# Expert outputs added to token rows in memory, slot by slot, over six batches

## The chip, the core and the metric

One core of one Trainium2 chip runs the whole kernel. The metric is the device time of one execution in microseconds (us), lower is better. Stretches and instructions are read from one execution recorded by the hardware profiler.

## The reference

Eight sequences of 512 tokens with 128 features are normalised, go through causal attention with 16 heads, and the result is gated by a mixture of experts (eight experts, each token uses two):

```python
xn = _layernorm(x, axis=-1)
s = _L0_attn_ref(xn, L0_attn_W_KQV, L0_attn_W_O)          # 16 heads of 8, rope, causal softmax
g = _silu(_L0_ffn_ref(xn, ...))                           # g = silu(xn + y)
x = x + s * g
# in _L0_ffn_ref: t = rmsnorm(xn) * norm_scale; top 2 of 8 experts by t @ gate_w + gate_b;
#   w = softmax of the two logits; y = sum over the two of w_e * (swiglu(t @ w1_e + b1_e) @ w2_e + b2_e)
```

## The kernel before

All work is laid out in one timeline of steps, 40 to a batch. `timeline()` builds it: `put(i, k, name, which)` appends an event to step k of stage i. Every engine walks the same list in order and picks out its own events, so the position of an event in the list fixes its place in each engine's queue. SyncE (SP) issues the plain DMAs, GpSimd (POOL) the indirect ones.

Stage b computes attention of batch b: in each step TensorE makes scores with keys as rows (L958), ScalarE their exponentials (L604), and beside them TensorE makes the scores of batch b+1 with queries as rows (L987), from which VectorE takes row maxima (L796 to L801). A batch's queries and keys are rotated and cut into three bf16 parts two stages ahead (`sum`, `hi`, `rest`, `mid`, `low`): ScalarE makes the copies, GpSimd the sum and the differences, except in batch 2, where VectorE does (`CUT_BY_DVE`, L347 to L353). The parts go to memory and come back in stacks `qs`, `ks`. Masks are either added by TensorE (batches 0, 6 and 7, `MASKED_BY_PE`) or set by GpSimd's selections (L522). Each group of four heads ends with products with V (`pv`), a copy (`oc`), transposes (`OT`), and a batch with `AT` and the output product `WO`.

The experts: in the prelude `route()` on VectorE finds each token's two experts and its place among rows sorted by expert. GpSimd scatters the scaled rows of `xall` to `sorted_d` with 64 indirect DMAs (`scatter`, L554), over the stage before batch 0 and batch 0 itself. The sorted rows make 72 slots of 128 rows of one expert. From batch 1 on there are 15 slots a batch: row load `xload`, weight copy `wcopy` (L665), transpose of the rows and output of the slot three places earlier in `F` (L1097, L1092), its copy out of PSUM (L672), the first products `H` and `H2` (L1104, L1040), VectorE's clamps (L862, L866), `tanh`, GpSimd's `lift` (L542, L546), VectorE's `glu`. `yout` stores a slot's outputs to `y_d`.

Combining: for each batch c, eight indirect DMAs gather the two expert outputs of each token from `y_d` (`gather`, L568), SyncE loads x, xn and s (`cload`, `sload`, L457 to L462), VectorE weights both outputs, adds them and xn (`mix` 0 to 3), ScalarE takes the tanh (`mtanh`, L680), VectorE multiplies and adds (`mix` 4 to 6) and SyncE stores (`out`, L465). Four of the eight rounds lie in batch 6, ten steps apart, the others in batch 7, nine apart. Their buffers are parts of `xall` and `third`; x, xn, s and the result have one buffer each. After the last batch the last head group's `OT`, `AT` and `WO` are followed by the last two passes and the last store.

The prelude sets the stacks to zero and rows 96 and up of `ks` to one: for the first set L508 and L510, for the second L530 and L534 in the event `clear`.

## Time and profile before

| | |
|---|---|
| median of 3 runs | 598.55 us (598.05 to 599.35) |
| profiled execution | 600.08 us, span 598.3 us |
| TensorE (PE) busy | 501.3 us, 84% of the span |
| VectorE (DVE) | 463.3 us, 77% |
| ScalarE (ACT) | 353.4 us, 59% |
| GpSimd (POOL) | 404.9 us, 68% |
| DMA | 67.02 MB moved, mean 112 GB/s |

All times count from the start of the span. In the names of rows, PE is TensorE's matmuls and PEld its weight loads, SPq SyncE's queue; `out<-in` are tensors with buffer numbers left out, so every part of `xall` is called `xall`. "busy" isn't the same as full use: matmuls are pipelined and their ends are modelled.

### The profile page before, as it was taken

The numbers are of one execution on the slowest core, as the hardware profiler recorded it, in microseconds if no ns is written. First come the engines' busy times: TensorE is split into PE (matmuls) and PEld (weight loads), VectorE is DVE, ScalarE is ACT, GpSimd is POOL, SyncE is SP. The second block draws the span as 40 slices with busy tenths as digits, with TensorE's granted clock in tenths as the row PEclk, the third lists the DMA queues.
The fourth block names the chain that finished last, engine by engine and source line by source line (L and its number), as shares of the span: only waits on it lengthen the run. The fifth ranks groups of instructions, "written<-read, shape, count | busy, mean of one in ns | idle before, by whom it ended". The sixth has DMA issues, their size and how long they took to land.

```text
span 598.3 us, 11950 instructions
## 1 busy us (share of the span) xinstructions
PE 501.3 (84%) x4010; PEld 327.2 (55%) x4010; DVE 463.3 (77%) x1199; ACT 353.4 (59%) x679; POOL 404.9 (68%) x513
## 2 busy tenths in 40 slices
PE   0490777878599999999999999999999996888965
PEld 0270222533276667767786777767776664444532
DVE  7939897688467979789887889789886985798562
ACT  0245010564475878677785877687876865456761
POOL 9349287777446966588665967597666867777740
PEclk9975755998789999999999999999999999899996
DMA  9957718316231244215331334216321435354651
GB/s 281 338 183 163 210 44 183 116 50 179 71 70 41 87 99 92 69 29 142 73 82 40 104 95 89 58 28 163 77 65 36 121 79 135 101 160 142 187 145 52
DMA packets 71815, 67.02 MB, mean 112 GB/s; under 512 B 9499, under 2 KB 63387, under 8 KB 69659
## 3 DMA queue, kind: packets, MB, share of 16 engines
q1 hardware_dynamic: 67659, 57.87, 36.3%
q0 software_dynamic: 4096, 8.40, 4.9%
q8 instruction: 32, 0.52, 0.4%
q14 instruction: 28, 0.23, 0.1%
HBM read 37.78 MB, written 28.45 MB: 111 GB/s over the span
## 4 chain that ended last, share of the span: by engine, by line
PE 50%; POOL 18%; DVE 10%; issue 9%; DMA 8%; ACT 2%; SPq 2%; ACTq 0%; DVEq 0%; POOLq 0%
POOL sorted_d L554 10%; PE bank L1032 9%; PE bank L987 7%; PE bank L958 6%; PE bank L1104 6%; PE bank L1092 5%; PE bank L1040 4%; PE bank L1061 4%; PE bank L996 3%; DMA xs<-sorted_d 3%; DMA xall<-xn_d 2%; PE bank L1082 2%; PE bank L1097 1%; DVE xall L721 1%; PE bank L1074 1%
## 5 line engine op out<-in xcount | busy, mean ns | idle before, releaser
L604 ACT ACTIVATE probs<-bank 128x512 f32<-128x512 f32 x320 | 188.8, 602 | 102.1 <-PE bank L968 62.6
L987 PE MATMUL bank<-ks,qs 96*128 96x512 bf16 (+3 forms) x512 | 131.9, 320 | 34.4 <-DVE expert L788 11.5
L542 POOL TENSOR_SCALAR lin<-lin,xall 128x128 f32<-128x128 f32 x144 | 90.4, 638 | 86.0 <-DVE lin L866 85.9
L958 PE MATMUL bank<-qs,ks 128*128 128x512 bf16 (+3 forms) x512 | 122.1, 303 | 4.2 <-ACT probs L604 2.9
L798 DVE TENSOR_REDUCE rowmax<-bank 128x1 f32<-128x512 f32 x128 | 87.9, 687 | 33.1 <-PE bank L996 32.6
L987 PEld LDWEIGHTS bank<-ks,qs 96*128 96x128 bf16 x512 | 46.0, 101 | 80.9 <-issue 27.9
L1032 PE MATMUL bank<-probs,vs 128*16 128x512 f32 (+3 forms) x1024 | 85.9, 456 | 0.7 <-ACT probs L604 0.7
L996 PE MATMUL bank<-mask,identb 128*128 128x256 bf16 (+1 forms) x320 | 85.7, 268 | 0.0
L800 DVE TENSOR_REDUCE rowmax<-bank 128x1 f32<-128x384 f32 x128 | 70.7, 552 | 11.7 <-PE bank L996 11.3
L554 POOL DMA_INDIRECT sorted_d<-xall,index x64 | 63.1, 986 | 19.1 <-issue 19.1
L665 ACT COPY xall<-weights 128x840 f32 x72 | 64.2, 891 | 6.7 <-DMA sorted_d<-xall,index 6.0
L522 POOL TENSOR_SCALAR_AFFINE_SELECT probs<-probs 128x384 f32<-128x384 f32 (+1 forms) x120 | 56.1, 499 | 9.4 <-ACT probs L604 9.4
L958 PEld LDWEIGHTS bank<-qs,ks 128*128 128x128 bf16 x512 | 45.2, 99 | 25.3 <-ACT probs L604 5.4
L796 DVE TENSOR_REDUCE rowmax<-bank 128x2 f32<-128x512 f32 x64 | 43.9, 685 | 18.2 <-PE bank L996 18.1
L568 POOL DMA_INDIRECT xall<-y_d,index x48 | 47.3, 985 | 14.5 <-issue 14.2
L546 POOL TENSOR_TENSOR lin<-lin,glu 128x256 f32<-128x256 f32 x72 | 52.7, 732 | 6.0
L1032 PEld LDWEIGHTS bank<-probs,vs 128*16 128x16 f32 x1024 | 24.1, 98 | 51.6 <-issue 45.6
L1104 PE MATMUL bank<-slot,xall 128*128 128x128 f32 x288 | 47.5, 288 | 5.4 <-issue 3.5
L866 DVE TENSOR_SCALAR lin<-bank,xall 128x128 f32<-128x128 f32 x144 | 52.0, 403 | 0.0
L672 ACT COPY slot<-bank 128x256 f32<-128x256 f32 (+1 forms) x75 | 27.5, 367 | 38.8 <-PE bank L1097 35.9
L1104 PEld LDWEIGHTS bank<-slot,xall 128*128 128x128 f32 x288 | 39.9, 192 | 17.1 <-issue 11.0
L1092 PE MATMUL bank<-xall,lin 128*128 128x128 f32 x288 | 45.7, 281 | 0.5
(165 smaller groups left out, 893.4 us busy)
## 6 DMA issues: line engine op xcount, KB each, us to landing
parts_d<-parts SPq DMA_DIRECT2D x8, 768.0 KB
ks<-parts_d SPq DMA_DIRECT2D x96, 64.0 KB
sorted_d<-probs SPq DMA_DIRECT2D x4, 1152.0 KB, 8.6
xs<-sorted_d SPq DMA_DIRECT2D x72, 64.0 KB, 2.2
y_d<-slot SPq DMA_DIRECT2D x72, 64.0 KB, 1.5
xall<-in_x SPq DMA_DIRECT2D x16, 256.0 KB, 4.3
xp<-xnT_d SPq DMA_DIRECT2D x14, 256.0 KB, 4.9
qs<-parts_d SPq DMA_DIRECT2D x16, 192.0 KB
```

Of the source, the lines that this page charges most:

```text
L542: nc.gpsimd.tensor_scalar(lin[:, a % HBUF, at], lin[:, a % HBUF, at], chosen[:, a % WBUF, LIN_B + c:LIN_B + c + 1], None, ALU.add).then_in ...
L554: nc.gpsimd.indirect_dma_start(out=sorted_d, out_offset=bass.IndirectOffsetOnAxis(ap=index[:, s, t:t + 1], axis=0), in_=xall[:, t, :], in_ ...
L604: nc.scalar.activation(dst, src, ACT.Exp, scale=float(DH) ** -0.5).then_inc(exp_done, 1)
L665: nc.scalar.copy(chosen[:, a % WBUF, :], src).then_inc(weights_chosen, 1)
L798: ins = v.tensor_reduce(rowmax[:, 3, hd:hd + 1], src, AX.X, ALU.max)
L800: v.tensor_reduce(rowmax[:, 2, hd:hd + 1], src[:, 0:384], AX.X, ALU.max)
L958: ins = nc.tensor.matmul(out[:, col:col + w], ks[par][:, h, P * kt:P * (kt + 1)], qs[par][:, h, P * kt:S], start=(n == 0 or not by_pe), st ...
L987: nc.tensor.matmul(out[:, col:col + w], qs[par][0:MROW, h, P * qt:P * (qt + 1)], ks[par][0:MROW, h, 0:w], start=(n == 0), stop=False, skip ...
L996: nc.tensor.matmul(dst, identb[:, :], m, start=False, stop=True, skip_group_check=True).then_inc(s_ready, 1)
L1032: ins = nc.tensor.matmul(bank[32 * c:32 * c + VC, PV_BANK, P * kt:S], vs[:, kt, HG * g + c, :], probs[:, g % 2, c, PT_AT[kt]:PT_AT[kt] + w ...
L1092: nc.tensor.matmul(dst[:, Y_AT], hid[:, a % HBUF, P * c:P * (c + 1)], w[:, W2_AT + D * c:W2_AT + D * (c + 1)], start=(c == 0), stop=False)
L1104: nc.tensor.matmul(dst[:, P * c:P * (c + 1)], w[:, P * c:P * (c + 1)], slot[:, a % FBUF, X_AT], start=True, stop=True)
```

## The change

- The rows of `xall`, `xs` and `sorted_d` get two more columns: the token's number and the weight of the expert for it. The zero rows of `sorted_d` are written from one row `pad_row`, whose token numbers point behind the real rows.
- The first 32 scatters carry the first expert's rows. Then GpSimd waits for all of them, copies the second weights into the column and sends the other 32. The weights are computed within `route()`.
- ScalarE copies a slot's output out of PSUM scaled by the weight column. `yadd` (GpSimd) adds the 128 rows to the rows of `xn_d` by an accumulating indirect DMA, each after the one before it has landed. `yout`, `y_d` and the gathers go.
- The slots are spread over 236 steps from batch 1 on, one in 3.15 steps, up to batch 6.
- Combining is wholly in batch 7 and behind it, a round each five steps: load xn (with both expert outputs in it), x and s into one of two sets of buffers, tanh, three passes, store.
- `CUT_BY_DVE` is batches 2 to 7, `MASKED_BY_PE` batches 0 and 6.
- Both `ks` are filled whole with ones, both `qs` with zeros, all in the prelude.

```diff
-IN_6 = 4
-SPACING = 9
+FFN_STEPS = 236
+MIX_AT, MIX_EVERY = 8, 5
...
-XBUF, FBUF, HBUF, WBUF = 6, 3, LAG, LAG + 1
-CUT_BY_DVE = (2,)
-MASKED_BY_PE = (0, 6, 7)
+XBUF, FBUF, HBUF, WBUF = 8, 3, LAG, LAG + 1
+CUT_BY_DVE = (2, 3, 4, 5, 6, 7)
+MASKED_BY_PE = (0, 6)
...
     for n in range(NF + LAG):
-        i, k = 1 + n // SLOTS, (n % SLOTS) * STEPS // SLOTS
+        k = STEPS + n * FFN_STEPS // (NF + LAG)
...
         if n >= LAG:
-            put(i, k + 1, "yout", n)
+            put(0, k + 2, "yadd", n)
 
     for c in range(B):
-        i, k = (6, 10 * c) if c < IN_6 else (7, SPACING * (c - IN_6))
-        for r in range(2 * NQ):
-            put(i, k + r, "gather", (c, r))
-        put(i, k + 8, "cload", c)
-        for m, d in enumerate((9, 10, 11, 12, 15)):
-            put(i, k + d, "mix", (c, m))
-        put(i, k + 14, "mtanh", c)
-
-        late = k + 16 if c < B - 1 else (8 - i) * STEPS + 13
+        k = MIX_AT + MIX_EVERY * c
+        put(7, k, "cload", c)
         if c < B - 1:
-            put(i, k + 8, "sload", c)
-        put(i, late, "mix", (c, 5))
-        put(i, late + 1, "mix", (c, 6))
-        put(i, late + 2, "out", c)
+            put(7, k, "sload", c)
+        put(7, k + 3, "mtanh", c)
+        late = k + 4 if c < B - 1 else STEPS + 13
+        put(7, k + 4, "mix", (c, 0))
+        put(7, late, "mix", (c, 1))
+        put(7, late, "mix", (c, 2))
+        put(7, late + 1, "out", c)
...
             sp.wait_ge(zeroed, 1)
-            z_d = sorted_d.rearrange("(p q r) d -> q p (r d)", p=P, q=4)
+            z_d = sorted_d.rearrange("(q n p) d -> q p n d", p=P, q=4)
             for q in range(4):
-                sp.dma_start(z_d[q], zero).then_inc(zero_rows, 16)
+                sp.dma_start(z_d[q], pad_row[:, :].unsqueeze(1).to_broadcast([P, NF // 4, RW])).then_inc(zero_rows, 16)
...
-                        atleast(sp, ready["F"], a - XBUF + 1)
+                        atleast(sp, y_added, 16 * (a - XBUF + 1))
                         sp.dma_start(xs[:, a % XBUF, :], sorted_d[a * P:(a + 1) * P, :]).then_inc(xs_in[a % XBUF], 16)
...
                     elif name == "cload":
 
-                        atleast(sp, mix_step, MIX * a)
-                        sp.dma_start(x_c, x_rows[a]).then_inc(c_in, 16)
-                        sp.dma_start(xn_c, xn_rows[a]).then_inc(c_in, 16)
+                        sp.wait_ge(y_added, 16 * NF)
+                        atleast(sp, mix_step, MIX * (a - 1))
+                        atleast(sp, out_done, 16 * (a - 1))
+                        sp.dma_start(y_c[a % 2], xn_rows[a]).then_inc(c_in[a % 2], 16)
+                        sp.dma_start(x_c[a % 2], x_rows[a]).then_inc(c_in[a % 2], 16)
                     elif name == "sload":
-                        atleast(sp, mix_step, MIX * a)
                         sp.wait_ge(s_out, 16 * (a + 1))
-                        sp.dma_start(s_c, s_rows[a]).then_inc(s_in, 16)
+                        sp.dma_start(s_c[a % 2], s_rows[a]).then_inc(c_in[a % 2], 16)
                     elif name == "out":
                         sp.wait_ge(mix_step, MIX * (a + 1))
-                        sp.dma_start(out_rows[a], t_c).then_inc(out_done, 16)
+                        sp.dma_start(out_rows[a], x_c[a % 2]).then_inc(out_done, 16)
...
-            for t in (ks[0], qs[0]):
-                nc.gpsimd.memset(t[:, :, :].bitcast(F32), 0.0).then_inc(stacks_made[0], 1)
-            pool.wait_ge(stacks_made[0], 2)
-            nc.gpsimd.memset(ks[0][MROW:P, :, :], 1.0).then_inc(stacks_made[0], 1)
-            pool.wait_ge(stacks_made[0], STACK_SETS[0])
+            for par in range(2):
+                nc.gpsimd.memset(ks[par][:, :, :].bitcast(F32), BF16_ONES).then_inc(stacks_made[par], 1)
+                nc.gpsimd.memset(qs[par][:, :, :].bitcast(F32), 0.0).then_inc(stacks_made[par], 1)
...
-                        s, t = a % 2, a // 2
+                            pool.wait_ge(consts_made, CONSTS)
+                        s, t = divmod(a, NT)
                         pool.wait_ge(rows_scaled, t + 1)
+                        if a == NT:
+
+                            pool.wait_ge(scattered, 16 * NT)
+                            nc.gpsimd.tensor_copy(xall[:, :, WEIGHT], wts[:, 1, :]).then_inc(second_weights, 1)
+                            pool.wait_ge(second_weights, 1)
...
+                    elif name == "yadd":
+
+                        n = a - LAG
+                        pool.wait_ge(slot_copied, slot_copies(a))
+                        if n == 0:
+                            pool.wait_ge(xn_out, 16 * B)
+                        atleast(pool, y_added, 16 * n)
                         nc.gpsimd.indirect_dma_start(
...
+                            out=xn_d, out_offset=bass.IndirectOffsetOnAxis(
+                                ap=xs[:, n % XBUF, TOKEN:TOKEN + 1].bitcast(U32), axis=0),
+                            in_=slot[:, a % FBUF, Y_AT], in_offset=None, compute_op=ALU.add).then_inc(y_added, 16)
...
-                        cols = slot_columns(a)
-                        nc.scalar.copy(slot[:, a % FBUF, cols], ring_bank((name, a))[:, cols]).then_inc(slot_copied, 1)
+                        atleast(act, y_added, 16 * (a - FBUF - LAG + 1))
+                        src = ring_bank((name, a))
+                        if a < NF:
+                            nc.scalar.copy(slot[:, a % FBUF, X_AT], src[:, X_AT]).then_inc(slot_copied, 1)
+                        if a >= LAG:
+                            n = a - LAG
+                            nc.scalar.mul(slot[:, a % FBUF, Y_AT], src[:, Y_AT],
+                                          xs[:, n % XBUF, WEIGHT:WEIGHT + 1]).then_inc(slot_copied, 1)
...
                     elif name == "mtanh":
-                        act.wait_ge(mix_step, MIX * a + 4)
-                        nc.scalar.activation(y_in[a % YBUF][1], y_in[a % YBUF][0], ACT.Tanh, scale=0.5).then_inc(mix_tanh, 1)
+                        act.wait_ge(c_in[a % 2], c_loads(a))
+                        atleast(act, mix_step, MIX * (a - 1))
+                        nc.scalar.activation(th_c[a % 2], y_c[a % 2], ACT.Tanh, scale=0.5).then_inc(mix_tanh, 1)
...
+                dve.wait_ge(e2_done, 1)
+                link(v.tensor_scalar(p1, e2, 1.0, None, ALU.add))
+                link(v.reciprocal(p1, p1))
+                link(v.tensor_scalar(wts[:, 0, :], p1, 0.5, None, ALU.mult))
+                link(v.tensor_tensor(wts[:, 1, :], wts[:, 0, :], e2, ALU.mult))
+                link(v.tensor_copy(xall[:, :, WEIGHT], wts[:, 0, :]))
...
+                        y, x = y_c[c % 2], x_c[c % 2]
+                        if m == 0:
                             dve.wait_ge(mix_tanh, c + 1)
-                            ins = v.scalar_tensor_tensor(y1, y2, 1.0, y1, ALU.add, ALU.mult)
+                            ins = v.scalar_tensor_tensor(y, th_c[c % 2], 1.0, y, ALU.add, ALU.mult)
```

## Rows read from the trace of the kernel before

**Rows 1.** Table of stretches, batches 1 and 4 to 7; busy us and clock.

```profile
161.70:229.80 68.10, 65.72 (x541) 46.80 (x542) 51.75 (x138) 49.02 (x96) 43.03 (x65) 0.95 0.33 77
362.20:428.20 66.00, 64.90 (x561) 47.30 (x560) 55.57 (x153) 49.80 (x97) 47.31 (x73) 1.00 0.32 80
428.20:491.20 63.00, 61.65 (x536) 44.20 (x535) 53.26 (x144) 45.72 (x91) 44.11 (x67) 1.00 0.30 78
491.20:546.20 55.00, 44.68 (x381) 24.46 (x380) 42.33 (x94) 30.02 (x53) 40.67 (x44) 0.94 0.47 128
546.20:583.00 36.80, 29.16 (x272) 15.46 (x270) 23.84 (x45) 26.30 (x51) 24.72 (x24) 0.98 0.61 169
```

**Rows 2.** Chain that ended last, from 545: start us, us, what.

```profile
554.26 0.40 SPq L465
...
554.70 0.51 SPq L457
555.25 5.09 DMA xall<-xn_d
...
561.16 0.64 ACT xall L680
563.35 0.70 DVE xall L922
564.07 0.37 SPq L457
564.49 3.34 DMA xall<-xn_d
571.54 0.37 SPq L457
571.97 5.54 DMA xall<-xn_d
589.86 0.27 DVE recip L884
```

**Rows 3.** DMA issues: tensors, queue, count, KB each, median us to landing.

```profile
xall<-in_x SPq DMA_DIRECT2D x16, 256.0 KB, 4.3
out<-xall SPq DMA_DIRECT2D x8, 256.0 KB, 2.6
xall<-s_d SPq DMA_DIRECT2D x7, 256.0 KB, 5.0
```

**Rows 4.** Groups by line and shape: count, busy us, mean ns, idle before.

```profile
L554 POOL DMA_INDIRECT sorted_d<-xall,index x64 | 63.1, 986 | 19.1 <-issue 19.1
L542 POOL TENSOR_SCALAR lin<-lin,xall 128x128 f32<-128x128 f32 x144 | 90.4, 638 | 86.0 <-DVE lin L866 85.9
L546 POOL TENSOR_TENSOR lin<-lin,glu 128x256 f32<-128x256 f32 x72 | 52.7, 732 | 6.0
L347 DVE TENSOR_TENSOR qk<-qk,qk_sin 128x1024 f32<-128x1024 f32 x1 | 1.2, 1215 | 0.0
L642 ACT ACTIVATE xall<-xall,rr 128x128 f32<-128x128 f32 x32 | 9.4, 386 | 0.0
```

**Rows 5.** Timeline of the start and of the scatters: start us, us, instruction.

```profile
13.30 6.49 DVE L703 TENSOR_SCALAR va<-mv 128x32 f32<-128x32 f32 x1
12.83 6.92 POOL L510 MEMSET ks<- 32x8192 bf16 x1
56.59 3.02 DVE L782 CAST index<-slot 128x32 uint32<-128x32 f32 x1
60.56 0.18 DVE L782 CAST index<-slot 128x32 uint32<-128x32 f32 x1
72.62 1.18 POOL L554 DMA_INDIRECT sorted_d<-xall,index  x1 [0.18 <-issue]
158.00 0.95 POOL L554 DMA_INDIRECT sorted_d<-xall,index  x1 [0.30 <-issue]
161.17 0.89 ACT L665 COPY xall<-weights 128x840 f32 x1 [5.96 <-DMA sorted_d<-xall,index]
```

145 lines of the change are left out of this document (51 added, 94 removed).

## The prediction

> **What bounds the kernel now.** I read first the table of stretches, one for each batch [rows 1]. Batches 1 to 5 (three alike, one is shown) each carry 15 expert slots and take 63 to 68 us with TensorE busy for all but 1 to 2.5 us: TensorE bounds them, with VectorE at 84% (55.57 of 66.00), ScalarE at 75% and GpSimd at 72%. Batch 6 has no slots: 55.0 us, TensorE idle for 10.3 of them, waits on gathers and combining among them. Batch 7 takes 36.8 us and the tail to 598.3 another 15.3. Next, the chain of work that ended last [rows 2]: between 554 and 572 it isn't matrix work but a loop. SyncE issues the loads of one batch's rows, they land, VectorE adds, ScalarE takes the tanh, VectorE does three more passes, and only then SyncE goes on to the next loads: 554.70, 564.07, 571.54, so 9.37 and 7.47 us a round. Last, the start [rows 5] and the group sizes and landings [rows 3, 4].
>
> **The work at the end, part by part.** The change moves all eight combining rounds into batch 7 and behind it, five steps apart. It makes a round cheaper (no gathers, no weighting; three passes of 0.69 us instead of seven) and gives it two sets of buffers. What decides is the order on SyncE. `out` of round c is put at step 13+5c, `cload` of round c+1 at the same step and after it. SyncE walks the list in order, and `out` waits for the three passes of its round. So loads c+1 are issued only when round c is mixed: the second set of buffers never has a load in flight beside the mixing. And `mtanh`, which now waits directly for the three loads of its round, stands in ScalarE's queue ahead of the next five exponentials. Queued behind that wait are the exponentials, behind them the products with V and the transposes on TensorE, and the copies.
>
> One round after the change, from the end of one mixing to the end of the next:
> - issue of `out` and of the loads up to the third: out to first load 0.44, first to second 0.55, and once more some 0.6 for the third: 1.6 us [rows 2].
> - landing of the third load after its issue: 5.0 us median now [rows 3], beside gathers that disappear. Two ends: 2.6 us, the median of a 256 KB store, and 5.5 us, the longest load piece of the chain (5.54; the others are 5.09 and 3.34) [rows 2]. I take 4.3 us, the median of the 256 KB x loads [rows 3], since gathers go and three loads and a store still share the queue.
> - tanh to the end of the mixing: 561.16 to 564.07, 2.9 us [rows 2].
> - together 1.6 + 4.3 + 2.9 = 8.8, with hand-overs 8.9 us; ends 7.2 and 10.1.
>
> Five steps of batch 7 take now 36.8/40 x 5 = 4.6 us, so ScalarE waits some 4 us in each round. The tail from the start of batch 7: ScalarE is at step 11 after 10.1 us, the first load about there or 1 us later, mixing 0 ends at some 14.3; six more rounds, 53.4; round 7 has two loads and only its first pass before the transposed outputs of the last head group, which VectorE has queued behind it: 0.4 + 4.3 + 0.8 + 0.7 = 6.2. From the reciprocal of that head group to the end is a fixed chain: 589.86 to 598.3, 8.4 us [rows 2]. Sum 82.3 us, against 598.3 - 546.2 = 52.1 now: **+30.2 us**.
>
> The Trainium skill, DMA: Bandwidth & Descriptors, section Anatomy of one DMA, puts a transfer at about 2.0 us plus its bytes over 436 GB/s. A store and three loads of 256 KB in a row would by that land 4.4 us (an estimate) after the first issue, not 5.9, each round would take about 7.4 us, and the result would be some 9 us lower; it would still be above the time before.
>
> **The slots in six batches.** A slot's cost on TensorE comes from two stretches: batch 5 has three first halves of a slot (transpose and four products) fewer than batch 4 and is 66.0 - 63.0 = 3.0 us shorter [rows 1], so a first half is 1.0 us; the second half has five of the first's nine matmul instructions or so, 0.5 us. Batches 1 to 5 lose 9 first halves and 11 second ones (13, 13, 13, 12, 13 slots): 9 + 5.5 = **-14.5 us**. Batch 6 gets the same 14.5 us, over 10.3 us of idle TensorE of which 1 to 2 stay idle: 55.0 + 14.5 - 8.9 = 60.6; from the other side, batch 4 without its slots (22.5) and without projections (the stretch of steps that holds them, some 4 us) plus masks (3) is 42.5, with the slots 57. I take 58.5, **+3.5 us**.
>
> What must stay hidden in these batches:
> - VectorE gets sum, rest and low of batches 3 to 7: 3 x 1.2 = 3.7 us a batch [rows 4], and loses 2.3 slots x 1.8 = 4.1. Same work in 62.5 us rather than 65.9: 88% busy. Its cover is thinner, above all in steps 10 to 20, where projections are multiplied too.
> - ScalarE's copy of a slot (0.376 us) becomes a copy and a scaled copy: 0.27 + 0.39 = 0.66 [rows 4], +0.28 x 12.7 = 3.6 us a batch. At 75% busy it costs nothing, and behind a late copy waits the H product of the same slot two steps on.
> - GpSimd loses the cuts and gains an indirect DMA per slot, priced as the scatter, 0.99 + 0.30 [rows 4]: per slot 2 x 0.64 + 0.73 + 1.29 = 3.3 us of a slot period of 3.15 steps, 4.9 us. With the selections it's busy for 83%.
> - `yadd` n waits for landing n-1. The trace shows no accumulating transfer. Its nearest rows: the last scatter, issued at 158.00, was waited for till 161.17 minus 0.1, so 2 to 3.1 us from issue to landing; while stacks load, a 256 KB load takes 5.5 us. Reading and writing the row may add; it can't land earlier than a scatter. I take 3 to 4 us, up to 6 while stacks load, twice a batch. Up to 4.9 us it costs nothing. Behind a GpSimd that waits stand lifts and selections, behind these VectorE's `glu` and TensorE's product with V.
> For the thinner covers together I put **+4 us**, ends 0 and +15. That SyncE no longer issues 72 stores, and TensorE masks one batch less, is worth nothing where these don't bound.
>
> **The start.** VectorE's tensor_scalar at L703 took 6.49 us, and ended with GpSimd's memset of 6.92 us beside it (12.83 to 19.75); the index cast at L782 took 3.02 us where its twin takes 0.18, and ended, at 59.6, with the other such memset [rows 5]. Both memsets go: four of 3.5 us stand at the start (till about 18.6), none beside the routing. L703 gains 1.3 to 2.7 us, L782 2.8. Against that, five small VectorE steps enter the routing (of the cast's 128x32 size, a fifth of a us each, the reciprocal more: 1.3 us with gaps; the exponential they read is made while the ranks are computed). So the first scatter is issued 2.8 to 4.2 us earlier. But its 64 scatters are one unbroken chain on GpSimd, 72.62 to 158.96, and batch 1's first weight copy waits for its end (5.96 us) [rows 5]. In its middle a drain comes in: the 32nd landing, 2.2 to 3.1 us, and a small copy. Net **-1.0 us**, between -1.7 and +2. The zero rows are now written in 520-byte pieces instead of 9216-byte ones; that lengthens their landings; their cover is that nothing before the scatters reads them and that the first stretch's loads wait behind the routing, and if the cover goes it is 1 to 2 us at the start, inside the bound on the other side.
>
> The Trainium skill, SBUF — State Buffer, section SBUF: two separate sides, calls the port pair of VectorE and GpSimd an exclusive lock, held for a whole instruction. By it VectorE gets in between two of the four memsets and the gain is the larger end, 2.7 us; if GpSimd kept the pair from one to the next, the smaller.
>
> **Sum.** -1.0 - 14.5 + 3.5 + 4 + 30.2 = +22.2 us. The profiled execution has a span of 598.3 and took 600.08; the median of the three runs is 598.55. I add the difference to the median: **620.8 us**, slower by 3.7%.
>
> **Rivals.**
> - *The rounds don't pace the end* (faster). If a round took no longer than its five steps, the tail would stay at 52.1 and the time be 598.55 - 8 = 590.5. The point from which it decides: the tail may reach 60.1 us, that is rounds of (60.1 - 28.9)/6 = 5.2 us. For it: gathers are gone, and the 3.34 us piece of the chain shows a short load. Against it: 2.9 us of tanh and passes and 1.6 of issue leave 0.7 us for a landing. Chance 0.05.
> - *All ends low*: round 7.2 us, no loss in the covers, start and batch 6 at their best: 620.8 - 11.9 - 4 - 0.7 - 1.5 = about 603, and no change if all of it is better by another 0.6%. The no-change part has a chance of 0.02.
> - *The covers are gone* (the spreading doesn't do what it says): VectorE with the cuts, or GpSimd with its waits, bounds batches 1 to 5 and these keep about 65 us: 620.8 + 12 = 633. For it: VectorE near 88%, GpSimd 83% with a wait in the middle. Against it: both idle in long pieces now. Chance 0.13.
> - *The accumulating DMA is the bound*: from 4.9 us a landing, each further us costs 72 us; at 6 us it is some 695. For it: nothing of its kind is in the trace. Against it: scatter landings. Chance 0.05.
> - *The forecast*, 606 to 632: 0.75.
>
> **Chances and range.** A difference under 0.2% (1.2 us) can't be told from none. Faster 0.05, same 0.02, slower 0.93. Forecast and lost covers together hold 0.88 and reach from 606 to 633, with rounds of 10.1 us beside lost covers to 641; leaving out the outermost parts the range is 606 to 640.
>
> **What would show it.** Right: in the chain that ended last, rounds of 8 to 10 us between SyncE's first loads, ScalarE waiting for the xn, x and s loads before each tanh, TensorE nearly idle behind, and its clock at the lower level there; batches 2 to 4 of about 62.5 us, batch 6 of 57 to 61. Wrong: rounds under 6 us; GpSimd waiting for its own DMA in most slots; batches 2 to 4 at 65 us or more.

## Result and the profile after

The changed kernel took 681.47 us, median of 4 runs (677.25 to 683.38), the kernel before 598.3 us (594.10 to 599.35): ratio 1.140, 95% interval [1.135, 1.145]. Forecast were 620.8 us and a range of 606 to 640. The sign was right and the size was not: the change costs 83 us where the sum had 22. Of the six runs of e10 below, the two more than 1.5% above its fastest are in a slower state and left out of its median.

The table of stretches of the kernel after, for batches 1, 3, 5, 6 and for batch 7 with the tail, answers to [rows 1]. Columns: stretch and length in us, busy us and instructions of TensorE, its weight loads, VectorE, ScalarE and GpSimd, granted clock, DMA share, GB/s.

```profile
164.10:233.60 69.50, 60.47 (x507) 43.20 (x515) 53.68 (x132) 48.49 (x101) 49.90 (x64) 0.97 0.37 72
315.50:393.30 77.80, 63.38 (x520) 44.97 (x528) 57.74 (x144) 49.30 (x104) 58.43 (x76) 0.93 0.36 67
...
470.90:546.70 75.80, 61.77 (x519) 43.75 (x525) 58.46 (x145) 48.85 (x104) 58.80 (x75) 0.95 0.35 64
546.70:604.00 57.30, 55.15 (x504) 38.76 (x511) 45.13 (x120) 41.50 (x87) 39.36 (x44) 1.00 0.31 48
604.00:681.60 77.60, 38.08 (x275) 16.55 (x279) 20.37 (x40) 30.00 (x59) 13.36 (x24) 0.73 0.39 109
```

Batches 3 and 5 have fewer instructions on TensorE than before and are 12 to 13 us longer than the kernel before needed (66.00, shown for batch 4 as one of three alike, and 63.00 in [rows 1]). TensorE, which was busy for all but 1 us of a batch, now stands still for 14 us of it, and its clock is no longer 1.00. Batch 6 came out as forecast (57.30 us for 58.5).

Below, a batch begins at the start of its first exponential in ScalarE's timeline. All times are of the profiled execution of each kernel, in us; the experiments are told further down.

| kernel | ahead of batch 0 | batch 0 | batches 1 to 5 | batch 6 | batch 7 and tail | span |
|---|---|---|---|---|---|---|
| before | 100.5 | 61.5 | 329.4 | 55.0 | 51.8 | 598.3 |
| after | 100.5 | 63.5 | 382.6 | 57.3 | 77.6 | 681.6 |
| e1_no_add | 103.6 | 63.8 | 344.1 | 57.5 | 78.5 | 647.5 |
| e2_plain | 102.9 | 63.5 | 352.1 | 55.8 | 78.0 | 652.1 |
| e3_own_rows | 104.1 | 64.6 | 347.3 | 57.9 | 78.4 | 652.4 |
| e4_loads_ahead | 102.5 | 63.5 | 385.2 | 56.7 | 58.6 | 666.5 |
| e5_masks_pe | 100.7 | 63.4 | 355.4 | 57.2 | 79.4 | 656.1 |
| e6_cuts_on_pool | 99.5 | 63.6 | 387.5 | 56.4 | 78.5 | 685.5 |
| e7_no_add_cuts_pool | 101.3 | 63.4 | 338.8 | 56.0 | 78.8 | 638.2 |
| e8_xload_early | 101.0 | 69.5 | 379.6 | 57.8 | 78.4 | 686.4 |
| e9_no_add_xload_early | 104.1 | 69.3 | 320.4 | 55.7 | 78.2 | 627.8 |
| e10_three_mends | 102.2 | 69.1 | 360.3 | 58.6 | 59.3 | 649.5 |
| e14_own_rows_mends | 100.2 | 70.3 | 333.5 | 55.6 | 58.7 | 618.2 |
| e15_plain_mends | 100.0 | 69.6 | 338.3 | 56.6 | 58.9 | 623.3 |
| e11_before_ones | 91.7 | 61.6 | 330.2 | 55.6 | 50.1 | 589.2 |
| e12_fills_apart | 100.1 | 63.4 | 382.3 | 56.8 | 78.3 | 680.8 |
| e13_zeros_later | 107.4 | 63.8 | 379.3 | 56.4 | 78.1 | 685.1 |
| e16_wide_zeros | 90.5 | 67.5 | 377.8 | 58.7 | 78.2 | 672.8 |
| e17_all_mends | 93.9 | 69.3 | 361.6 | 58.3 | 58.4 | 641.4 |

Of the 83.3 us between the first two rows, 53.2 lie in batches 1 to 5, 25.8 in the tail, 4.3 in batches 0 and 6, none ahead of batch 0. Each row is one profiled execution: e1, e2 and e4 have the same instructions ahead of batch 0 as the kernel after and start it 2.0 to 3.1 us later, so a difference of some 3 us in that column says nothing.

**Where a batch loses its time.** The chain of work that ended last, in batch 3 of the kernel after (start us, us, what):

```profile
366.38 8.79 DMA xn_d<-slot,xs
...
375.90 1.62 POOL xn_d L554
377.52 1.38 POOL probs L510 x3
...
378.94 2.33 PE bank L1008 x16
```

One accumulating store is issued at 366.38, 1.7 us after SyncE began to issue the nine loads of the stacks, and takes 8.79 us to land. GpSimd stands before the next one until 375.90. Queued behind it are the selections of the probabilities, and behind those TensorE's product with V. In SyncE's own timeline the slot loads are queued behind the same stack loads (start us, us, count):

```profile
364.64 1.05 SPq L421 DMA_DIRECT2D qs<-parts_d  x3
365.73 2.03 SPq L421 DMA_DIRECT2D ks<-parts_d  x6
367.80 0.82 SPq L439 DMA_DIRECT2D xs<-sorted_d  x2
```

The table of stretches, cut into pieces of 4 us there, shows the price on TensorE:

```profile
366.00:370.00 4.00, 3.51 (x31) 2.89 (x28) 3.96 (x13) 3.88 (x10) 3.54 (x4) 1.00 0.83 133
370.00:374.00 4.00, 0.00 (x0) 0.00 (x0) 1.08 (x3) 0.37 (x2) 0.05 (x1) 0.96 0.76 121
374.00:378.00 4.00, 2.08 (x8) 1.14 (x9) 1.17 (x2) 1.18 (x4) 2.10 (x4) 0.50 0.25 69
378.00:382.00 4.00, 3.06 (x19) 1.27 (x20) 0.70 (x3) 1.44 (x2) 3.75 (x7) 0.50 0.26 33
382.00:386.00 4.00, 4.00 (x34) 2.94 (x36) 2.50 (x7) 1.77 (x5) 1.33 (x2) 0.76 0.20 20
```

Nothing ran on TensorE for 6 us (it waited for the slot's rows until 375.41, then for the selections until 378.94), and from 374 to about 384 the granted clock was at its lower level, 1.2 GHz: an idle stretch is paid for twice. Batches 1 to 5 have five such stops with this one, of 2.9 to 8.3 us, and beside them 34 us at the lower clock.

Three waits of the whole span, from the table of waits (engine, line, what it waited for: us, times, longest), tell the same chain; none of the three is among the twelve longest of the kernel before:

```profile
POOL xn_d L554 <- DMA xn_d<-slot,xs: 40.6, 14, 5.9
PE bank L1008 <- POOL probs L510: 40.1, 16, 8.3
...
DVE lin L865 <- POOL lin L530: 30.6, 19, 5.0
```

**The tail** went as forecast. In its chain a round reads, from store to store:

```profile
616.30 0.38 SPq L455
616.72 0.51 SPq L448
617.27 0.55 SPq L449
617.87 3.86 DMA xall<-s_d
621.75 0.64 ACT xall L670
622.41 0.70 DVE xall L886
623.13 0.70 DVE xall L895
623.86 0.70 DVE xall L898
624.58 0.38 SPq L455
```

From store to store the six full rounds take 8.1 to 9.0 us, 8.45 on average (616.30 to 667.00), each made of issue, a landing of 3.7 to 4.6, the tanh and three passes; the forecast round was 8.9.

### The profile page after: what moved, and what is told of

The parts are those of the page before. It is cut to its first block, busy times and chain, and to the rows that moved or that the text cites. A ratio compares the mean times of both kernels' runs of the same rounds, so it can differ in the third digit from the quotient of the medians.

```text
span 681.6 us, 11858 instructions
## 1 busy us (share of the span) xinstructions
PE 502.6 (74%) x3914; PEld 329.0 (48%) x3970; DVE 467.3 (69%) x1183; ACT 367.0 (54%) x748; POOL 436.0 (64%) x531
## 3 DMA queue, kind: packets, MB, share of 16 engines
q0 software_dynamic: 12416, 8.99, 9.9%
## 4 chain that ended last, share of the span: by engine, by line
PE 25%; POOL 24%; DMA 17%; DVE 15%; issue 12%; ACT 3%; SPq 3%; ACTq 0%; another core or an unknown queue 0%; POOLq 0%; DVEq 0%
POOL sorted_d L544 9%; DMA xn_d<-slot,xs 8%; PE bank L1008 7%; POOL xn_d L554 5%; DMA xall<-s_d 4%; POOL lin L526 3%; POOL probs L510 3%; PE bank L963 3%; PE bank L1037 3%; PE bank L934 2%; PE bank L1080 2%; DMA xs<-sorted_d 2%; PE bank L1016 2%; POOL lin L530 2%; PE bank L1068 2%
## 5 line engine op out<-in xcount | busy, mean ns | idle before, releaser
L554 POOL DMA_INDIRECT xn_d<-slot,xs x72 | 121.8, 1691 | 67.6 <-DMA xn_d<-slot,xs 40.6
L526 POOL TENSOR_SCALAR lin<-lin,xall 128x128 f32<-128x128 f32 x144 | 118.0, 1002 | 36.5 <-DVE lin L855 36.1
L794 DVE TENSOR_REDUCE rowmax<-bank 128x1 f32<-128x512 f32 x128 | 87.7, 685 | 57.8 <-PE bank L972 57.2
L1008 PE MATMUL bank<-probs,vs 128*16 128x512 f32 (+3 forms) x1024 | 92.4, 485 | 40.2 <-POOL probs L510 40.1
L510 POOL TENSOR_SCALAR_AFFINE_SELECT probs<-probs 128x384 f32<-128x384 f32 x144 | 80.7, 753 | 48.0 <-ACT probs L589 47.9
L934 PE MATMUL bank<-qs,ks 128*128 128x384 bf16 (+3 forms) x456 | 102.6, 299 | 10.4 <-ACT probs L589 9.4
L796 DVE TENSOR_REDUCE rowmax<-bank 128x1 f32<-128x384 f32 x128 | 70.6, 551 | 7.5 <-PE bank L972 7.0
L934 PEld LDWEIGHTS bank<-qs,ks 128*128 128x128 bf16 x512 | 45.4, 100 | 34.4 <-ACT probs L589 15.3
L530 POOL TENSOR_TENSOR lin<-lin,glu 128x256 f32<-128x256 f32 x72 | 54.3, 754 | 6.0
L865 DVE SCALAR_TENSOR_TENSOR lin<-tanh_g,lin 128x256 f32<-128x256 f32 x72 | 34.0, 473 | 30.7 <-POOL lin L530 30.6
L792 DVE TENSOR_REDUCE rowmax<-bank 128x2 f32<-128x512 f32 x64 | 43.9, 685 | 14.5 <-PE bank L972 14.2
L1080 PEld LDWEIGHTS bank<-slot,xall 128*128 128x128 f32 x288 | 41.8, 197 | 8.9 <-issue 6.3
## 6 DMA issues: line engine op xcount, KB each, us to landing
sorted_d<-pad_row SPq DMA_DIRECT2D x4, 1170.0 KB, 15.3
```

What stands on the lines that cost most here:

```text
L510: nc.gpsimd.affine_select(out=blk, in_=blk, compare_op=ALU.is_ge, fill=0.0, base=0, pattern=[[0, blk.shape[1]], [1, P]], channel_multiplie ...
L526: nc.gpsimd.tensor_scalar(lin[:, a % HBUF, at], lin[:, a % HBUF, at], chosen[:, a % WBUF, LIN_B + c:LIN_B + c + 1], None, ALU.add).then_in ...
L554: nc.gpsimd.indirect_dma_start(out=xn_d, out_offset=bass.IndirectOffsetOnAxis(ap=xs[:, n % XBUF, TOKEN:TOKEN + 1].bitcast(U32), axis=0), i ...
L794: ins = v.tensor_reduce(rowmax[:, 3, hd:hd + 1], src, AX.X, ALU.max)
L796: v.tensor_reduce(rowmax[:, 2, hd:hd + 1], src[:, 0:384], AX.X, ALU.max)
L934: ins = nc.tensor.matmul(out[:, col:col + w], ks[par][:, h, P * kt:P * (kt + 1)], qs[par][:, h, P * kt:S], start=(n == 0 or not by_pe), st ...
```

## Experiments

### What in the adding costs the batches: e1, e2, e3

e1 leaves the additions to memory out (the output holds only the normalised rows where the sums should be), e2 stores without adding (the last slot of a token wins), e3 adds into rows of its own per slot (nothing is summed by token) and waits for none before it. e1 and e3, and with them e7, e9 and e14, change one thing more: SyncE may load rows into a slot's buffer when the output of that slot is copied, and no longer waits until its add has landed.

```
e1  -  nc.gpsimd.indirect_dma_start(out=xn_d, ..., compute_op=ALU.add).then_inc(y_added, 16)
e2  -  ..., in_offset=None, compute_op=ALU.add).then_inc(y_added, 16)
    +  ..., in_offset=None).then_inc(y_added, 16)
e3  -  atleast(pool, y_added, 16 * n)
    -  out=xn_d, ... ap=xs[:, n % XBUF, TOKEN:TOKEN + 1].bitcast(U32) ... then_inc(y_added, 16)
    +  out=y_d,  ... ap=own[:, n:n + 1] ...                            then_inc(y_out[a % FBUF], 16)
```

> The 72 accumulating indirect DMAs of GpSimd and every wait for them are left out (so the expert outputs never reach the rows of xn, and the result lacks them). Batch 3 takes 77.8 us in the changed kernel, 65.9 before. If the DMAs are to blame, by their issue or by the wait for the one before (theories issue and wait), batch 3 falls to 62 to 64 us and the whole to about 615 us. If VectorE's cuts bound these batches (theory cuts), batch 3 stays at 75 or more.

> The same DMAs write the rows instead of adding to them, with the same waits (the result is not the sum). Theory issue: a plain one takes 0.99 us to issue instead of 1.7, GpSimd has room again and batch 3 is about 66 us. Theory wait: landing after 2.2 instead of 3.3 us, but still 5 to 8 while stacks load: batch 3 at 72 to 75. Theory cuts: no change, 77.

> The DMAs add as before, but to rows of their own in another tensor, so none waits for the one before (the expert outputs don't reach xn's rows, and the result lacks them). Theory wait: batch 3 falls to 64 to 67 us, the whole to about 630. Theory issue: batch 3 stays at 76 or more, since GpSimd's time is the same. Theory cuts: no change.

Measured: e1 650.92 us, ratio to before 1.082 [1.070, 1.094]; e2 656.20, 1.091 [1.077, 1.104]; e3 652.44, 1.084 [1.073, 1.097]. Without the adds batches 1 to 5 lose 38.5 us; with plain stores still one at a time they lose 30.5, with adds that don't wait for each other 35.3. e3 keeps GpSimd's time for 72 accumulating stores, and its batches 1 to 5 are only 3.2 us longer than e1's: that time by itself costs little, and the waiting costs most. e2 shortens both that time and each landing, so it can't tell them apart. Batch 3, for which the expectations had ranges, took 70.6 us in e1 (62 to 64 expected), 73.9 in e2 (72 to 75 by the theory of the wait) and 74.1 in e3 (64 to 67 by that theory), and the whole of e1 and e3 came out 36 and 22 us above the expected 615 and 630. Something besides the adds is left, and e9 finds it. GpSimd's groups by line and shape (count, busy us, mean ns, idle before), first of the kernel after, then of e2:

```profile
L554 POOL DMA_INDIRECT xn_d<-slot,xs x72 | 121.8, 1691 | 67.6 <-DMA xn_d<-slot,xs 40.6 <-ACT slot L660 11.7 <-issue 10.2
L526 POOL TENSOR_SCALAR lin<-lin,xall 128x128 f32<-128x128 f32 x144 | 118.0, 1002 | 36.5 <-DVE lin L855 36.1
```

```profile
L526 POOL TENSOR_SCALAR lin<-lin,xall 128x128 f32<-128x128 f32 x144 | 94.8, 664 | 52.4 <-DVE lin L855 51.3
L554 POOL DMA_INDIRECT xn_d<-slot,xs x72 | 81.3, 1129 | 53.1 <-DMA xn_d<-slot,xs 28.6 <-ACT slot L660 11.4 <-issue 8.6
```

An accumulating store holds GpSimd for 1.69 us, a plain one 1.13. The operation behind it starts after 1.1 us in both kernels, but ends half a microsecond later when the store accumulates (1002 and 664 ns for the same tensor_scalar), so it is read from start to start and not from the duration alone. From issue to landing the store takes 3.35 us in the median and 4.18 on average in the kernel after, 2.55 and 3.30 in e2; 11 of 72 landings are over 6 us (the longest 9.1), and all of them lie beside stack loads. The next add starts 0.7 us after a landing that it waits for.

The Trainium skill, DMA: Bandwidth & Descriptors, section Queues, rings and completion order, says that a DMA engine takes turns between the queues that have work for it, a packet at a time, so an indirect store and the stack loads share the same engines. The trace agrees as far as it shows: the DMA engines were busy for 0.83 and 0.76 of the first two stretches of 4 us in the landing of 8.79 us. Its section Rules for kernel authors says that an accumulating transfer must wait for the one before if both touch the same bytes, as another write in between is lost; no run here shows the loss, and the mends below keep that wait wherever sums are wanted.

### Who was late: e5, e6, e8

```
e5  MASKED_BY_PE = (0, 6)  ->  tuple(range(B))
e6  CUT_BY_DVE = (2, 3, 4, 5, 6, 7)  ->  (2,)
e8  XLOAD_AHEAD = 5  ->  12
```

> The changed kernel with the masks of the probabilities put on TensorE in every batch, so that GpSimd has no selections at all (in the changed kernel they take 94.5 us of it in batches 1 to 5 and 7, 15.7 us a batch). What is added on TensorE is 40 mask matmuls a batch of 0.24 to 0.29 us, about 10 us. Theory 'GpSimd and its one-at-a-time chain of adds is late, and TensorE waits for its selections' (40.1 us of waits for selections): the selections leave that queue, GpSimd is free for the adds, and batches 2 to 5 come down from 78 to where TensorE with its 10 us more stands, 72 to 75; in all 660 to 672 us. Rival 'VectorE with its cuts is the limit': nothing of VectorE's work changes, batches stay at 78 or grow as TensorE gets 10 us more: 680 to 700 us. Rival 'the chain of adds itself, issue to landing, is the period': batches stay at 76 to 78.

> The changed kernel with the three cuts (sum, rest, low) of batches 3 to 7 back on GpSimd, as they were before. GpSimd gets three instructions of 2.1 to 2.3 us a batch more, VectorE three of about 1.2 us less. Theory 'GpSimd is late': batches 2 to 5 grow by 4 to 7 us each, 697 to 710 us in all. Rival 'the cuts made VectorE the limit': batches come down by 3 to 5 us each, 661 to 670 us.

> The changed kernel with each slot's load of sorted rows issued 12 steps ahead of its use in place of 5 (the buffers allow it: eight of them, of which the one is free some 17 steps ahead). In the changed kernel TensorE waited 11.8 us in batch 3 for such loads, queued behind the stacks' loads. Theory 'late loads are part of it': the waits go, batches 3 to 5 lose 3 to 8 us each, in all 660 to 672 us. Rival 'GpSimd would be late just the same': what TensorE no longer waits for a load it waits for selections; within 4 us of the changed kernel's 681.

Measured: e5 655.51 us, 1.097 [1.088, 1.107]; e6 689.05, 1.154 [1.146, 1.161]; e8 684.26, 1.146 [1.130, 1.161]. With the selections off GpSimd, batches 1 to 5 lose 27.2 us although TensorE gets their masks: what was queued behind the waiting add was the cost. The cuts on VectorE were not it: back on GpSimd they make the batches 4.9 us longer. That is less than the 16 to 28 that the expectation had for a GpSimd that is late, and fits a GpSimd whose trouble is when it is held and not how much it does. Early slot loads alone give 3.0 us in these batches and cost 6.0 in batch 0, where SyncE now stands 7 steps sooner before the last scatter's landing, with other work behind it. TensorE's waits for rows are gone in e8, those for selections are not. The expectation overlooked one thing: a slot's buffer also holds the token numbers that its add reads, so it comes free when that add lands. `yadd` of the slot eight earlier stands 13 or 14 steps ahead of a slot's first use, and a load 12 steps ahead must wait for its landing. SyncE stands so 59 times for 263.2 us in e8, and 27 times for 59.3 us in the kernel after.

### What was left without adds: e7, e9

```
e7  e1, and  CUT_BY_DVE = (2, 3, 4, 5, 6, 7)  ->  (2,)
e9  e1, and  XLOAD_AHEAD = 5  ->  12
```

> As e1_no_add (the weighted additions to memory are left out), and the cuts of batches 3 to 7 back on GpSimd. In e1_no_add batches 3 to 5 still took 68 to 71 us where the prediction had 62.5. Theory 'VectorE with the cuts costs the rest': batches 3 to 5 come to 62 to 65, in all 625 to 635 us. Rival 'it is late loads of sorted rows (25.6 us of waits of TensorE in e1_no_add) or the spacing of the slots': batches 3 to 5 stay at 67 to 71, in all 643 to 652 us.

> As e1_no_add (the weighted additions to memory are left out), and each slot's load of sorted rows issued 12 steps ahead of its use in place of 5. Open is why batches 3 to 5 of e1_no_add still took 68 to 71 us at a granted clock of 0.95 to 0.98, where batches of the kernel before took 66 at 1.00 with more slots in each. Theory 'late loads': each of TensorE's waits of some 5 us for sorted rows is followed by a stretch at 1.2 GHz; with the loads early both go, and batches 3 to 5 take 62 to 65 us at 0.99 to 1.00, the span 628 to 637. Rival 'VectorE or ScalarE with its two copies a slot is the limit': batches 3 to 5 stay at 67 to 71, span 643 to 650.

Measured: e7 640.38 us, 1.072 [1.069, 1.075]; e9 630.69, 1.054 [1.047, 1.062]. In e1 batch 3 took 70.6 us and in e7 72.8, so the cuts are not the cause there. Over batches 1 to 5 e7 is 5.3 us shorter than e1, 4.6 of them in batch 1, so that the cuts cost VectorE nothing at all is not shown. In e9 it took 63.9; its row of the table of stretches:

```profile
302.80:366.70 63.90, 60.76 (x529) 43.54 (x529) 55.97 (x144) 48.92 (x103) 38.23 (x63) 1.00 0.33 68
```

Of e1, for the same batch, the table of waits has

```profile
PE bank L1065 <- DMA xs<-sorted_d: 4.9, 1, 4.9
```

and a clock of 0.95. One wait of 5 us for rows queued behind the stack loads, and the slower stretch behind it, make the 6.7 us. With adds gone early loads give 23.7 us (344.1 to 320.4), with adds in place 3.0. Together the two causes account for 382.6 - 320.4 = 62.2 us. Of these the adds alone, with the loads early (e8), keep 59.2 and the late loads alone (e1) 23.7: they overlap. How much of e8's small gain is such overlap and how much SyncE's standing for the adds is not separated. 320.4 is near what was forecast for these batches (329.4 - 14.5 + 4 = 318.9).

### The mends together, and the chain taken out: e10, e14, e15

```
e10 = e5 and e8 and e4
e14 = e3 with the same three,  e15 = e2 with the same three
```

> The changed kernel with what the runs so far point to, together: no selections on GpSimd (masks on TensorE in every batch), the slots' loads 12 steps ahead, the loads of the last stage three steps earlier in SyncE's queue. Theory: the mends add up, 681 - 26 (selections) - 15 to 19 (loads of the last stage), and a further 0 to 12 from the early slot loads, which had nothing to give while selections were late: 624 to 642 us. Rival: TensorE is now full (10 us more of masks in each batch), so the early loads find nothing: 640 to 650. By neither does it come under the kernel before: adding by memory costs GpSimd 1.7 us a slot that the store through SyncE did not.

> e10_three_mends (masks on TensorE in every batch, slots' loads 12 steps ahead, last stage's loads three steps earlier), and the accumulating stores go to rows of their own, none waiting for the one before (the sums by token are so left out). In e10 TensorE is busy for 65 to 66 us of batches of 71 to 74. Theory 'the one-at-a-time chain is what is left' (in e10, 48 of 71 adds start 0.7 us after the landing of the one before): batches 2 to 5 take 66 to 68.5 us, span 620 to 632. Rival 'GpSimd's own time for an accumulating store (1.65 us, and the operations behind it slowed from 0.66 to 0.97 us) is what is left': batches stay at 70 to 74, span 640 to 650.

> e10_three_mends with plain stores in place of accumulating ones (same rows, still one after the other; the last slot of a token wins, so the sums are left out). A plain store holds GpSimd 1.07 us in place of 1.62 and lands after 2.6 us in place of 3.4. Theory 'the chain is what is left': a period of at least 3.3 us in place of 4.1 leaves shorter runs of catching up, batches 2 to 5 at 67 to 70, span 624 to 636. Rival 'the waits come from the landings of 6 to 8 us beside the stack loads, which a plain store has too': 70 to 73, span 638 to 648.

Measured: e10 652.4 us (655.21 over all six runs, from 647.24 to 659.59), a ratio of 1.092 (the recorded interval, [1.094, 1.107], lies a little higher): above both ranges of the expectation (its profiled span, 649.5, is in the second), and only 3 us under e5, though its tail is 20.1 us shorter than e5's. By the two profiles the early loads give much of that back: batch 0 is 5.7 us longer than in e5 and batches 1 to 5 4.9. e14 619.82, 1.036 [1.032, 1.041]; e15 625.55, 1.046 [1.041, 1.051]. Batch 2 of e10 and batch 3 of e14, from the table of stretches:

```profile
240.30:314.20 73.90, 66.35 (x567) 47.22 (x565) 55.68 (x144) 49.51 (x104) 46.26 (x52) 0.95 0.39 68
```

```profile
308.00:374.00 66.00, 64.19 (x570) 45.85 (x572) 56.03 (x145) 49.32 (x103) 48.46 (x53) 1.00 0.44 77
```

With the same work on every compute engine, and accumulating stores that hold GpSimd just as long, e14 takes 26.8 us less in batches 1 to 5 (360.3 and 333.5), and TensorE is full again. That is the price of waiting for landed adds, GpSimd's wait for the one before and SyncE's for its buffers taken together, as e14 takes out both. The second is not free: in e10 SyncE stands for adds 59 times, 243.5 us in all, and in batch 5 the load of the rows to be projected is queued behind two slot loads that do so; TensorE then waited 4.14 us for it, to 479.08:

```profile
470.99 5.16 SPq L439 DMA_DIRECT2D xs<-sorted_d  x2
476.19 0.43 SPq L386 DMA_DIRECT2D xp<-xnT_d  x1
```

In batch 2 it is GpSimd that is late: it waited 5.77 us for a landing, to 251.78, and behind the lift queued there VectorE's `glu` came late and TensorE stood for 5.06 us. In e10 47 of the 71 intervals between adds are catching up: the next starts within 0.85 us of the landing, 4.0 us after the one before at best, where an add comes every 5.6 us on average. After a landing of 7 to 8.7 us the chain needs several slots to be in time again. Plain stores (e15: at best 2.97 us), with every wait left in, catch up faster and give 22.0 of the 26.8 us. They also hold GpSimd for less time, which by e1 and e3 is worth little, so it is the length of the chain that costs.

### The tail: e4

```
-        put(7, k, "cload", c)
+        put(7, k - 3, "cload", c)
-            put(7, k, "sload", c)
+            put(7, k - 3, "sload", c)
```

> Loads of a combining round three steps earlier, so ahead of the store of the round before in SyncE's list. If the order on SyncE sets the end, a round shrinks from 8.5 to 5.5 to 6 us (the store's landing 2.6, issue 1.6, landing 4.3 and mixing 2.9 over two rounds) and the whole loses 18 to 22 us. If ScalarE or the DMAs set it, it loses under 5.

Measured: 669.15 us, 1.112 [1.102, 1.123]; the tail fell by 19.0 us, from 77.6 to 58.6, as the theory had it. The whole fell by 15.1 us in the profiled executions, where the start and batches 1 to 5 came out 2.0 and 2.6 us longer, and by 12.3 in the medians: less than the 18 to 22 expected. SyncE's timeline of e4 (start us, us) has a round's loads ahead of the store of the round before:

```profile
628.88 0.36 SPq L448 DMA_DIRECT2D xall<-xn_d  x1
629.28 0.51 SPq L449 DMA_DIRECT2D xall<-in_x  x1
629.83 0.51 SPq L452 DMA_DIRECT2D xall<-s_d  x1
630.88 0.38 SPq L455 DMA_DIRECT2D out<-xall  x1
```

Stores now follow each other after 5.0 to 6.2 us. That the order of SyncE's list, and not the amount of work, set the tail is shown.

### The start: e11, e12, e13, e16, e17

e11 is the kernel before with one part of the change alone: the key stacks get their ones with the one fill that they have anyway, and the second fill of 32 rows goes.

```
e11 -  nc.gpsimd.memset(t[:, :, :].bitcast(F32), 0.0)      # ks and qs, both pairs
    +  nc.gpsimd.memset(t[:, :, :].bitcast(F32), fill)     # BF16_ONES for ks, 0.0 for qs
    -  nc.gpsimd.memset(ks[0][MROW:P, :, :], 1.0) ...; nc.gpsimd.memset(ks[1][MROW:P, :, :], 1.0) ...
e12 = after, the fills of ks[1], qs[1] moved back into "clear"
e13 = e12, the four zero-row writes moved behind the eight stores of xn
e16 = e12, and
    -  z_d = sorted_d.rearrange("(q n p) d -> q p n d", p=P, q=4); pad_row broadcast 18 times
    +  z_d = sorted_d.rearrange("(q p r) d -> q p (r d)", p=P, q=4); pad_rows [P, 18 * RW]
e17 = e16 and e10
```

> The kernel before with one part of the change alone: the key stacks are filled with ones by their one fill, and the second fill of 32 rows with ones (6.92 us on GpSimd for the first pair of stacks) is left out. Theory of the prediction: 1 to 3 us off the start, 595.5 to 597.5 where before stands at 598.5. Rival (as in the changed kernel, where the stack loads and scatters came no earlier): within 0.5 us of before.

> The changed kernel with the two fills of the second pair of stacks back at their place before (ahead of the fill of the value tiles, after the first cuts), still one fill of ones. In the changed kernel four fills of 3.5 us stand back to back on GpSimd from 4.43 to 18.29 us, and VectorE's first short operation on the variances takes 4.68 us until their end; in the kernel before plus this part alone (e11) rows are normalised from 16.4 us in place of 20.7, and batch 0 starts at 91.7 us in place of 100.5. Theory 'the back-to-back fills took the gain of the start': rows are normalised 4 us earlier and batch 0 starts at 94 to 97 us, 4 to 7 us off the 681.5. Rival 'the zero rows in pieces of 520 bytes hold SyncE's queue (13.90 us of issue) and the DMA engines, and with them the store of the rows, the transposed rows, the parts and the stack loads': batch 0 starts at 99 to 101 us just the same.

> As e12_fills_apart, and the four writes of zero rows stand behind the eight stores of normalised rows in SyncE's queue in place of ahead of them. Theory 'the zero rows' writes delay the start': the stores of normalised rows go out from 17 to 29 us; what is behind the zero rows now, the transposed rows and the parts, comes no earlier than before, so batch 0 starts at 95 to 101 us: no gain, or a loss, as 13.9 us of issue are moved and not removed. Rival 'the engines were full, and moving relieves them': batch 0 starts at 90 to 94.

> As e12_fills_apart, and the zero rows with their token column are laid out 18 to a partition (as they were before, without the columns), so that each of the four writes goes in pieces of 9.4 KB in place of 520 bytes; empty rows then point at 2304 rows behind the tokens' in place of 128. In e12 VectorE's path came 4 us earlier, yet SyncE was in the four writes until 26.5 us and in the stores of rows until 40.2, and batch 0 started at 100.1 us. Theory 'the pieces of 520 bytes held SyncE's queue and the engines': the four are issued in 3 to 4 us, the parts go out at 39 to 41 in place of 45.7, batch 0 starts at 91 to 95, span 671 to 677. Rival 'the wider rows of the scatters or the routing's five more operations hold it': 98 to 101, span 679 to 683.

> All mends together, with the sums by token as the change has them: e10_three_mends and e16_wide_zeros. The theory gives e10's span less the start's 8 us, 638 to 645 in all; the chain of adds stays, so batches 1 to 5 stay at 69 to 74, and the kernel before (598) stays ahead by some 40 us. A rival that the start's gain is given back later, as GpSimd's scatters and the adds are what follow: 646 to 652.

Measured: e11 589.47 us (6 runs), 0.985 [0.979, 0.990], so 1.0 to 2.1% faster than the kernel before; e12 681.50, 1.140 [1.133, 1.146]; e13 688.42, 1.151 [1.143, 1.159]; e16 674.33, 1.124 [1.114, 1.133]; e17 642.24, 1.071 [1.062, 1.080].

e11 starts batch 0 at 91.7 us in place of 100.5 and keeps it to the end: some three times the larger end of what was expected. Why the changed kernel has none of that is told by VectorE's and SyncE's timelines. After, then e11 (the first short operation on the variances, after the 32 aggregations; the same that took 6.49 us in [rows 5]):

```profile
13.65 4.68 DVE L693 TENSOR_SCALAR va<-mv 128x32 f32<-128x32 f32 x1
...
14.79 3.50 POOL L499 MEMSET qs<- 128x4096 f32 x1
```

```profile
13.94 0.18 DVE L699 TENSOR_SCALAR va<-mv 128x32 f32<-128x32 f32 x1
```

And SyncE, after, e12 and e16 (zero rows, stores of xn, parts, first stack loads):

```profile
11.61 13.90 SPq L367 DMA_DIRECT2D sorted_d<-pad_row  x4
25.55 13.19 SPq L371 DMA_DIRECT2D xn_d<-xall  x8
...
44.41 0.65 SPq L405 DMA_DIRECT2D parts_d<-parts  x1
50.23 1.08 SPq L421 DMA_DIRECT2D qs<-parts_d  x3
```

```profile
12.15 14.31 SPq L367 DMA_DIRECT2D sorted_d<-pad_row  x4
...
45.69 0.65 SPq L405 DMA_DIRECT2D parts_d<-parts  x1
50.96 1.09 SPq L421 DMA_DIRECT2D qs<-parts_d  x3
```

```profile
11.69 3.15 SPq L367 DMA_DIRECT2D sorted_d<-probs  x4
17.36 12.21 SPq L371 DMA_DIRECT2D xn_d<-xall  x8
...
38.40 0.37 SPq L405 DMA_DIRECT2D parts_d<-parts  x1
42.15 1.08 SPq L421 DMA_DIRECT2D qs<-parts_d  x3
```

Two things took the gain, one behind the other. GpSimd's four fills stand back to back from 4.43 to 18.29 us. VectorE's statistics and aggregations ran beside the first three, but its tensor_scalar, begun at 13.65 in the third, ended only with the fourth (18.33 us). With them apart (e12) VectorE's chain is 4 us earlier and nothing comes of it, because SyncE is still in its queue: it needs 13.9 us to issue four writes in pieces of 520 bytes, and 3.15 for the same rows in pieces of 9.4 KB. e16 takes both away and starts batch 0 at 90.5. Whether it is SyncE's time to issue the small pieces or their landing (15.3 us in the median, and 8.9) that holds the start is not separated. Moving the small pieces behind the stores (e13) makes it 107.4, outside both ranges of its expectation. Of the 9.6 us of e16 against e12, batch 1 keeps 5.5, as it starts behind the last scatter; at the end 8.0 are left, since batches 1 to 5 are 4.5 us shorter in e16, which no run explains. e17 keeps as much, 641.4 against e10's 649.5, inside the 638 to 645 expected.

## Why the prediction was right or wrong

- **Tail: right.** +25.8 us for +30.2. The round was summed at 8.9 and measured 8.45; the landing of the third load was taken at 4.3 and measured 3.7 to 4.6. By the estimate from the Trainium skill (DMA: Bandwidth & Descriptors, section Anatomy of one DMA — SWDGE (gpsimd) path) the loads land 4.4 us after the store's issue; measured 5.4 (616.30 to 621.73), between that and the 5.9 of the sum. That section's fit is of DMAs issued by GpSimd, and these are SyncE's. The round of 7.4 from it was further off than the 8.9 from rows.
- **Slots in six batches: near, and hidden.** With the adds out and loads early, batches 1 to 5 take 320.4 us; the forecast was 318.9, and 314.9 without the +4 for thinner covers. Batch 6 took 57.3 for 58.5. The cuts on VectorE are worth at most some 5 us in five batches, in either direction (e6, e7).
- **"What must stay hidden", the +4 us: the step that failed.** Batches 1 to 5 are 63.7 us longer than it had, and the prediction's own sign of being wrong, batches 2 to 4 at 65 us or more, came true (77.6 to 81.9). In the step's own terms:
  - *"priced as the scatter, 0.99 + 0.30"*: an accumulating store is busy on GpSimd for 1.62 us in the median where the scatter took 0.99, some 8 us a batch of 12.7 slots. By itself it costs little: e3 has it, and its batches 1 to 5 are 3.2 us longer than e1's; e14 has it and e15 has not, and e14 is the shorter.
  - *"I take 3 to 4 us, up to 6 while stacks load. Up to 4.9 us it costs nothing"*: the median, 3.35, is in the range and the mean of 4.18 is under the bound, and still the landing is the cause. The bound compared an average with a period. The chain is serial, GpSimd waits in order, and 11 landings were 6.3 to 9.1 us; behind each GpSimd stood idle for 1.5 to 5.9 us before the next add, and what was named as standing behind it, selections and then TensorE's product with V, had no slack, as TensorE was busy for all but 1 us of a batch. After that the chain catches up at 4.0 us a slot at best, so the lateness lasts: in 31 of the 71 intervals the next add starts right behind a landing.
  - The clock was not priced in these batches at all: each of the five stops of TensorE of 2.9 to 8.3 us comes with 3.4 to 10.2 us at 1.2 GHz.
  - *Slot loads behind stack loads* were not in the list of what must stay hidden. TensorE waited up to 5.9 us for rows, and without any add late loads cost 23.7 us (e1 and e9). The kernel before, which also loads five steps ahead, has no such wait; that it is the slots' new places among the steps is argued and not tested.
  - So the rival "accumulating DMA is the bound" named the right mechanism, with a chance of 0.05 and a price (72 us for each microsecond over 4.9) that looks at the average only. "The covers are gone" named GpSimd with its waits too, at 0.13, and had 633 us.
- **Start: off, and near only by luck.** -1.0 us was forecast up to batch 1, and +2.0 measured. That the 64 scatters gate batch 1 was right: it starts 4.0 to 4.2 us after the last of them is issued, before, after and in e11, e12, e13 and e16. The drain in their middle was sized well, as the chain from first to last issue takes 2.0 us more (87.35 for 85.38). What failed is the first scatter, which was to come 2.8 to 4.2 us earlier and came at 72.66 for 72.62. What stands ahead of it and of batch 0 on VectorE and SyncE decides that: in e11, with the second fills gone, both come 8.8 us earlier, and in e16, with the zero rows in large pieces, 6.2 and 9.6 us earlier than in e12. So a gain taken for some 3 us was worth 8.8, and the zero rows' pieces, put at "1 to 2 us if the cover goes", took all of it. On the fills, the prediction's reading of the Trainium skill (SBUF — State Buffer, section SBUF: two separate sides), that VectorE gets in between two memsets, did not come true: the tensor_scalar waited past the border at 14.79, and the smaller end of the step's gain was the right one: it ended at 18.33 in place of 13.30 + 6.49 = 19.79. The index cast did gain its 2.8 us (0.18 for the 3.02 of [rows 5]).

What stays open: why e10's runs spread by 1.9% where those of the kernel before beside them spread by 1.3%; what SyncE's standing for adds costs by itself, as no run takes out that wait alone; and why the slot loads fall behind the stack loads only after the change.

## What to carry to other kernels

A wait in an in-order queue is priced by its worst cases and by what stands behind it, not by its mean against a period: list the longest landings beside the heaviest traffic, and ask whether the engine at the end of the chain has slack. Two causes of one late batch can overlap, so that taking one away shows little (3 us) until the other is gone (23.7 us). Before a load is issued earlier, ask what frees its buffer: here it was the landing of an add, and the queue that issues the loads stood for it, with other loads behind. Try the small parts of a change alone: here one fill less, on the kernel before, is the only version that is faster (589.5 us), while inside the whole change its gain was lost to where the other fills stand and to the small pieces of the zero rows.

## What the runs showed of the hardware

- An indirect store that accumulates holds GpSimd 1.62 us in most cases, a plain one to the same rows 1.07; the landing is some 0.8 us later (3.35 and 2.55 in the median), and the software queue moved 12416 packets in place of 4352 for the same bytes.
- Of 72 landings of such a store 11 took 6.3 to 9.1 us, all of them beside stack loads: nine loads in nine of the cases, four in the other two.
- Four writes of 1170 KB each, in pieces of 520 bytes, took SyncE 13.9 us to issue and landed after 15.3 us in the median; in pieces of 9.4 KB 3.15 and 8.9 us.
- Of four fills back to back on GpSimd, the last two kept a VectorE tensor_scalar, 0.18 us without them (e11), for 4.68 us, past the border between the two.
- With 6 us without a matmul, to 375.41, the granted clock was at the lower level from 374 to about 384.
